# Self-attention queries and keys of a decoder layer: padded projection against packed projection and copies into place

## The chip, the cores and the metric

The kernel runs on one core of one Trainium2 chip. The metric is the device time of one execution in microseconds (us); smaller is better. Engines are named TensorE (PE, with its weight loads as PEld), VectorE (DVE), ScalarE (ACT), GpSimd (POOL) and SyncE (SP). SP computes nothing here: it issues all plain DMA transfers, in the order of its program. POOL issues the indirect ones.

## The reference, cut to what matters

One pre-norm decoder layer on 8 batches of 112 tokens with 256 features: causal self-attention with 16 heads of 16 features, cross-attention to 375 context rows with a mask, and a mixture of 8 experts with a gated linear-attention scan. What the change touches is this:

```python
q = (x @ Wq + bq).reshape(B, S, H, Dh).transpose(0, 2, 1, 3)   # S = 112, H = 16, Dh = 16
k = (x @ Wk + bk).reshape(B, S, H, Dh).transpose(0, 2, 1, 3)
v = (x @ Wv + bv).reshape(B, S, H, Dh).transpose(0, 2, 1, 3)
scores = jnp.einsum('bhqd,bhkd->bhqk', q, k) / jnp.sqrt(jnp.float32(Dh))
scores = jnp.where(causal[None, None], scores, jnp.float32(-jnp.inf))
attn = jax.nn.softmax(scores, axis=-1)
h = jnp.einsum('bhqk,bhkd->bhqd', attn, v)
```

Here x is the layer norm of the layer's input. After it come the output projection, the cross-attention (`xattn`) and the experts (`ffn`), which the change leaves as they are.

## The kernel before, in words

Everything of one batch is on chip. The work is cut into *stages*; a stage is a handful of instructions of one engine for one batch, one attention unit or one tile of expert rows. The class `Plan` (L116 to L449) lists the stages with a duration, a rank, the stages they need, and for some an earliest time `at`, and simulates five in-order engines (T for TensorE, V, A, P, S for SyncE) in Python when the kernel is built. At each step it takes the stage that can start first, and among equals the one of lowest rank (`COST`, `BIAS` and `SLACK`, L41 to L100, hold durations, shifts of ranks and a tolerance). The outcome is one list of stages for each engine, `order`, and a PSUM bank for each TensorE stage. The engines' programs, `@blk.sync` (L671), `@blk.tensor` (L758), `@blk.vector` (L1064), `@blk.scalar` (L1446) and `@blk.gpsimd` (L1611), are written by walking these lists. The plan's times matter for the order alone. At run time each engine executes its list strictly in order and waits on semaphores.

The self-attention part of batch b has these stages:
- V and P `stats`, V `xn`: layer norm (L1166 to L1175, L1633 to L1635). T `xnT` (L766) and A `xnT` (L1459): its transpose, features on partitions.
- T `qp` and T `kp`: the projections of queries and keys, features on the output's partitions. A head has 16 features, but the attention reads each head from a slot of 32 partitions of its own (TensorE's operands for head j start at partition 32j), with a constant in row 16 of the slot that carries the row maximum through the matmul. So the host pads the weights to 4 x 4 x 32 = 512 columns, and a projection is 4 groups of 128 columns times 2 halves of the contraction, 8 `matmul` calls that the profile counts as 16 instructions. All matmuls carry line L763 and all transposes L766, the helpers' lines; the projections are those of `ps<-xnT,wqk`.
- V `qp` (L1190) and V `kp` (L1197): PSUM to `qT` and `kT`, scaled, with bias. Both are 128 x 448, and both tiles have two buffers, by b % 2.
- T `v` and V `v` (L1206): the values, not padded.
- Two units of 8 heads, stages named with ("s", b, h): T `S` (mask `ps<-cmb,idb`, then `ps<-kT,qT`), V `max` (L1246), T `mT`, V `q2` (L1225), T `st` (mask `ps<-cmT,idb`, then `ps<-q,kT`), A `exp` (L1476), T `pv` (`ps<-pT,va`), A `oT`. An `S` and an `st` hold four of the eight PSUM banks each.
- T `nrm`, `onT`, `oproj` and their copies: the output projection.

The cross-attention has four units ("c", b, g) for each batch, with `cxT`, `cxp`, and the masks `mkb` and `mkT` that POOL makes from `mki` and `mti` (L1665, L1670); T `cross_q` projects its queries (`ps<-xnT,bdq`). The list `UNITS` fixes the order of units: the six self units of batches 0 to 2, then for each b three cross units of b, both self units of b + 3, and the last cross unit of b.

SP's program (L671 to L755) has two parts. The first is a fixed prelude, L693 to L724: the loads of the first two batches of x, constants, `wqk` in two halves (L695, L698), the other weights, context and mask of the first batches, and last `nwc` (L722) and one row of zeros to HBM (L724). It is in the order of the code; the plan knows nothing of it. Only then comes `for what, t in order["S"]`: the next masks (`ldmask`, L676 and L677), contexts (`ldctx` L682, `ldctxT` L690), zeroing of a scratch tensor (`zero`, L734), the experts' weights (`later`, L741), and later `kd` and `out`. A mask is loaded into the one buffer after POOL has used the last one.

Of the kernel before, what the change touches and what calls it, by code (L numbers as in the profile page):

```python
# [4 lines left out]
NB, S, D, NK = 8, 112, 256, 375  # L5
# [76 lines left out]
        "ones": (1.34, 1.34), "pad": (0.86, 0.83), "qTf": (0.69, 0.66), "qg": (0.74, 0.74),  # L82
        "qgf": (0.69, 0.66), "scatter": (2.22, 2.19), "set": (1.72, 1.69), "stats0": (0.87, 0.87),
        "stats1": (0.89, 0.88), "stats2": (0.86, 0.83), "xn0": (0.72, 0.72), "xn1": (0.72, 0.72)},
    "S": {"kd": (0.35, 0.35), "out": (0.3, 0.3), "ldmask": (0.75, 0.75), "ldctx": (0.35, 0.35), "ldctxT": (1.3, 1.3), "zero": (0.4, 0.4),
        "later": (0.4, 0.4)},
}
BIAS = {
    "T": {"G": -83, "Sc": -420, "Ss": -736, "cb": 287, "cnt": 238, "fT": 168, "fo": 911, "inf": 154,
          "kTx": -101, "kp": 131, "nrm1": 23, "okx0": -319, "okx1": -63, "onT0": 80, "oproj1": 92, "ovx0": 70,  # L90
          "ovx1": -382, "pkf": 86, "pvs": 205, "pvx": 17, "qTx": 271, "qgT": -181, "qp": -112, "siT": 83,
# [7 lines left out]
}  # L99
SLACK = {"T": 0.15, "V": 0.1, "A": 0, "P": 0.3, "S": 0}  # L100
# [14 lines left out]

class Plan:  # L116
# [1715 lines left out]
```

## Time and profile before

| what | us |
|---|---|
| median of 3 runs | 482.72 |
| lowest, highest | 481.85, 485.2 |
| the profiled execution, its time | 485.7 |
| its span, first to last instruction | 483.8 |
| mean granted TensorE clock | 0.982 of full |

The profile is one execution. Its span is 1.9 us shorter than its time. The attention takes roughly the first 250 us, the experts and the scan the rest. Busy times are sums of the spans of instructions in each engine; a wait shows as idle time before an instruction, in square brackets in the timeline, with what ended it. In rows of DMA issues on SP ("SPq") the duration is that of the issuing command on SP, not of the transfer.

### The profile page before, as it was taken

How to read it: one execution, taken by the hardware profiler on the slowest of the kernel's cores; microseconds unless marked ns; L12 is line 12 of the kernel's file. 1: busy time of each engine (PE TensorE's matmuls, PEld its weight loads, DVE VectorE, ACT ScalarE, POOL GpSimd, SP SyncE). 2: the span in 40 equal slices, each digit the busy share in tenths (PEclk: the TensorE clock that was granted, in tenths of full speed). 3: DMA queues.
4: the chain of work that ended last, by engine and by line, in shares of the span. 5: the costliest groups of instructions: out<-in, count | busy, mean ns of one | idle time of the engine just before them, and what ended most of it. 6: DMA issues, size and time to landing. Idle time of an engine off the chain costs nothing.

```text
span 483.8 us, 13296 instructions
## 1 busy us (share of the span) xinstructions
PE 459.2 (95%) x4852; PEld 346.8 (72%) x4852; DVE 309.9 (64%) x1008; ACT 241.1 (50%) x660; POOL 183.2 (38%) x240
## 2 busy tenths in 40 slices
PE   4897999999989999998989999899999999999997
PEld 4786777777856866775666666667576679888886
DVE  4565455666856556678796456897755468777564
ACT  1131234334124344543446687767787766656562
POOL 7336012313934222054242126835642135533320
PEclk9999799999969999999999999999999999999999
DMA  8862355776710403022221134344724231121201
GB/s 223 204 133 98 116 172 161 216 227 167 231 58 30 103 3 67 29 40 61 38 56 60 47 124 151 122 152 136 247 70 161 93 127 39 50 85 33 67 11 58
DMA packets 30640, 51.63 MB, mean 107 GB/s; under 512 B 3425, under 2 KB 21602, under 8 KB 30578
## 3 DMA queue, kind: packets, MB, share of 16 engines
q1 hardware_dynamic: 27138, 39.64, 27.3%
q0 software_dynamic: 3440, 11.15, 8.3%
q8 instruction: 41, 0.67, 0.6%
q14 instruction: 21, 0.17, 0.1%
HBM read 29.28 MB, written 21.50 MB: 105 GB/s over the span
## 4 chain that ended last, share of the span: by engine, by line
PE 76%; DVE 7%; SPq 5%; DMA 4%; POOL 4%; issue 3%; ACT 2%; DVEq 0%; POOLq 0%; ACTq 0%
PE ps L763 67%; PE ps L766 8%; DMA kv<-kd_d,idk 2%; SPq L690 2%; DMA mti<-in_maskT 1%; SPq L710 1%; ACT pT L1476 1%; POOL st L1635 1%; DVE y L1272 1%; POOL W L1716 1%; DVE jnk L1241 1%; SPq L722 1%; DMA xbo<-in_x 1%; SPq L717 0%; POOL st L1633 0%
## 5 line engine op out<-in xcount | busy, mean ns | idle before, releaser
L1476 ACT ACTIVATE pT<-ps 125x672 f32<-125x672 f32 (+1 forms) x96 | 61.4, 667 | 88.4 <-PE ps L763 86.6
L763 PE MATMUL ps<-wm,xsT 128*128 x232 | 83.6, 491 | 1.9 <-DVE kd L1356 1.9
L1241 DVE CUSTOM_DVE_ANT_0 jnk<-ps,mkb 112x375 bf16<-112x375 f32 x128 | 63.1, 545 | 25.2 <-PE ps L763 24.8
L763 PEld LDWEIGHTS ps<-wm,xsT 128*128 128x128 f32 x232 | 40.7, 190 | 24.4 <-issue 22.1
L1701 POOL DMA_INDIRECT xs<-xs_d,idg x29 | 28.3, 977 | 43.0 <-PE ps L766 35.2
L763 PE MATMUL ps<-xnT,wqk 128*128 128x112 f32 x256 | 34.8, 296 | 1.1 <-ACT xnT L1459 1.1
L763 PEld LDWEIGHTS ps<-xnT,wqk 128*128 128x128 f32 x256 | 33.5, 211 | 2.9 <-ACT pT L1476 1.1
L763 PE MATMUL ps<-cxT,cqT 32*112 32x375 f32 x256 | 29.9, 537 | 2.4 <-ACT pT L1476 1.0
L763 PE MATMUL ps<-q,cxT 32*125 32x112 f32 x768 | 30.4, 287 | 0.0
L763 PEld LDWEIGHTS ps<-q,cxT 32*125 32x125 f32 x768 | 24.6, 187 | 7.8 <-issue 7.8
L1665 POOL TENSOR_SCALAR mkb<-mki 112x375 bf16<-112x375 int32 x8 | 12.2, 1520 | 40.9 <-DVE mxz L1241 38.0
L1353 DVE SCALAR_TENSOR_TENSOR kd<-ps,u 128x512 f32<-128x512 f32 x29 | 19.9, 688 | 11.5 <-ACT u L1535 11.2
L1246 DVE TENSOR_REDUCE mxz<-ps 112x2 f32<-112x224 f32 x64 | 21.1, 384 | 9.5 <-PE ps L763 9.5
L1531 ACT ACTIVATE u<-ps 128x512 f32<-128x512 f32 x29 | 17.3, 595 | 18.0 <-PE ps L763 17.3
L1574 ACT ACTIVATE okb<-okb,sm 112x64 f32<-112x64 f32 x64 | 21.4, 339 | 9.0 <-DVE sm L1398 8.9
L763 PE MATMUL ps<-mkT,idb 125*125 125x336 bf16 x128 | 24.5, 315 | 1.1 <-DVE mxz L1241 0.9
L763 PE MATMUL ps<-pT,cxp 125*32 125x112 f32 x768 | 25.4, 267 | 0.0
L1739 POOL DMA_INDIRECT kv<-kd_d,idk x16 | 15.4, 961 | 26.3 <-PE ps L763 24.0
L763 PEld LDWEIGHTS ps<-pT,cxp 125*32 125x32 f32 x768 | 17.8, 111 | 10.0 <-issue 6.8
L1746 POOL TENSOR_TENSOR qg<-okb,dc 112x256 f32<-112x256 f32 x16 | 12.0, 750 | 31.3 <-ACT okb L1574 31.3
L1684 POOL DMA_INDIRECT xs_d<-y,idu x16 | 16.2, 1015 | 15.6 <-DVE idu L1328 12.1
L763 PEld LDWEIGHTS ps<-mkT,idb 125*125 125x125 bf16 x128 | 16.3, 139 | 7.4 <-issue 2.4
(233 smaller groups left out, 1068.4 us busy)
## 6 DMA issues: line engine op xcount, KB each, us to landing
kd_d<-kd SPq DMA_DIRECT2D x29, 384.0 KB, 2.5
xs_d<-xs SPq DMA_DIRECT2D x8, 896.0 KB, 6.6
wm<-in_wmoe SPq DMA_DIRECT2D x8, 768.0 KB, 4.5
cxT<-in_ctxT SPq DMA_DIRECT2D x32, 93.8 KB, 3.4
cx<-in_ctx SPq DMA_DIRECT2D x8, 375.0 KB
mki<-in_mask SPq DMA_DIRECT2D x8, 164.1 KB
mti<-in_maskT SPq DMA_DIRECT2D x8, 164.1 KB
wqk<-in_wqk SPq DMA_DIRECT2D x2, 512.0 KB, 5.0
```

The lines of the kernel that those rows point to most:

```text
L763: return e.matmul(o, l, r, start=start, stop=stop)
L766: return e.transpose(o, i, ident[0:n, 0:n])
L1241: e.tensor_tensor_reduce(jnk[:, j % 2, :], ps[0:S, bk, 0:NK], mkb[:, b % 2, :], 1.0, -3e38, ALU.add, ALU.max, mxz[:, n % 2, 0, c:c + 1]).t ...
L1246: e.tensor_reduce(mxz[:, n % 2, :, c], ps[0:S, bk, 0:2 * S].rearrange("p (g n) -> p g n", g=2), axis=X, op=ALU.max).then_inc(v_mx, 1)
L1353: e.scalar_tensor_tensor(kd[:, t % RD, 0:512], ps[:, slot["pkf", t][0], 0:512], 0.0, u[:, r, :], ALU.min, ALU.subtract).then_inc(v_ls, 1)
L1476: e.activation(pT[0:w, n % RP, 2 * i:2 * i + 2, 0:m], ps[0:w, b0:b1 + 1:b1 - b0, 0:m], ACT.Exp).then_inc(a_pT, 1)
L1531: e.activation(u[:, r, :], ps[:, slot["pkf", t][0], 0:512], ACT.Abs).then_inc(a_sp, 1)
L1574: last = e.activation(w, w, ACT.Exp, bias=s4[:, h:h + 1], accum_out=s4[:, 4 + h:5 + h])
L1665: e.tensor_scalar(mkb[:, b % 2, :], mki[:, :], 0.0, -1e20, ALU.is_equal, ALU.mult).then_inc(p_mkb, 1)
L1684: e.indirect_dma_start(out=xs_d.ap(), out_offset=bass.IndirectOffsetOnAxis(ap=idu[:, k, b:b + 1], axis=0), in_=y[:, b % RY, :], in_offset= ...
L1701: e.indirect_dma_start(out=xs[:, t % RX, :], out_offset=None, in_=xs_d.ap(), in_offset=bass.IndirectOffsetOnAxis(ap=idg[:, t:t + 1], axis= ...
L1739: e.indirect_dma_start(out=kv[:, t % RK, :], out_offset=None, in_=kd_d[g].ap(), in_offset=bass.IndirectOffsetOnAxis(ap=idk[:, b, j:j + 1], ...
```

## The change

1. **Unpadded projections.** The weights `wqk` lose their padding: 256 columns for queries and 256 for keys. One T stage `qk` replaces `qp` and `kp`: 2 x 2 x 2 = 8 `matmul` calls into one bank. One V stage `qk` with two instructions writes a new tile `flat` (two buffers), in which head i of 8 has rows 16i to 16i + 15.
2. **Copies into place.** A new S stage `lay` carries the rows of each head to its slot in `qkT` (`qT` and `kT` are now its two halves) by 8 DMAs from SBUF to SBUF, each 16 partitions with 4 rows of 112 floats. It waits for V `qk` of its batch and, from batch 2 on, for the `q2` and `st` of the self unit that last read the buffer. T `S` of self units waits for `d_lay` in place of `v_qp` and `v_kp`.
3. **Slots.** V `slots` sets the constants of the unused rows once at the start: two memsets over `qkT`. Padding rows 17 to 31 of keys are now ones, and meet zeros in the queries.
4. **Plan.** `COST` and `BIAS` are new in nearly every entry, `SLACK` of V goes from 0.1 to 0, and the plan charges TensorE 0.09 when two stages in a row use the array in different tilings (`modes`, `SWITCH`). `at` of the projections is 7.5 and of `v` 12.0 (before: 9.0, 12.0 and 16.0). SP's prelude stays as it is but for the smaller `wqk` and bias.

The core of the diff:

```diff
-        "V": ... "kp": (0.54, 0.62), "qp": (0.54, 0.62)
+        "V": ... "slots": (2.0, 2.1), "qk": (0.66, 0.74)
+        "T": ... "qk": (1.79, 1.95)
+    "S": {"lay": (3.6, 3.6), ...
-SLACK = {"T": 0.15, "V": 0.1, "A": 0, "P": 0.3, "S": 0}
+SLACK = {"T": 0.15, "V": 0, "A": 0, "P": 0.3, "S": 0}
+STARTS = {"S": "row", "at": "half", "tm": "half", "pv": "column"}
+ENDS = {"S": "row", "st": "row", "at": "half", "tm": "half", "pv": "column"}
+SWITCH, SHUN = 0.09, 0
...
-    LANDS = {"gx": 2.6, ... "ldmask": 3.5, ...
+    LANDS = {"lay": 2.6, "gx": 2.6, ... "ldmask": 4.0, ...
...
+        add("V", ("slots", 0), 2.0, -1000, at=0.7)
...
-            self.pair("qp", b, 1.8, 0.63, r, x, [("V", ("q2", ("s", b - 2, 1))), ("P", ("bq", 0))], at=9.0)
-            self.pair("kp", b, 1.8, 0.63, r + 1, x, [("T", ("st", ("s", b - 2, 1)))], at=12.0)
-            self.pair("v", b, 0.9, 0.43, r + 2, x + [("T", ("qp", b)), ("T", ("kp", b))], [("T", ("pv", ("s", b - RA, 1)))],
-                      at=16.0)
+            add("T", ("qk", b), 1, r, x, ("V", ("qk", b)), at=7.5)
+            add("V", ("qk", b), 1, r, [("T", ("qk", b)), ("P", ("bq", 0)), ("S", ("lay", b - 2))])
+            add("S", ("lay", b), 1, r, [("V", ("qk", b)), ("V", ("q2", ("s", b - 2, 1))), ("T", ("st", ("s", b - 2, 1)))])
+            self.pair("v", b, 0.9, 0.43, r + 2, x + [("T", ("qk", b))], [("T", ("pv", ("s", b - RA, 1)))], at=12.0)
...
+                turn = SWITCH if eng == "T" and modes(stage)[0] != mode else 0.0
+                at = max(t, clock[eng] + SLACK[eng] + SHUN * turn)
...
-        wqk = sbuf(att, "wqk", [128, 2, 2, 512])
+        wqk = sbuf(att, "wqk", [128, 2, 2, 256])
+        flat = sbuf(att, "flat", [128, 2, 2, 2, S])
-        qT = sbuf(att, "qT", [128, 2, 4, S])
-        kT = sbuf(att, "kT", [128, 2, 4, S])
+        qkT = sbuf(att, "qkT", [128, 2, 2, 4, S])
+        qT, kT = qkT[:, :, 0, :, :], qkT[:, :, 1, :, :]
...
             for what, t in order["S"]:
+                if what == "lay":
+                    e.wait_ge(v_qk, 2 * t + 2)
+                    if t == 0:
+                        e.wait_ge(v_cst, 2)
+                    elif t >= 2:
+                        e.wait_ge(v_q2, turn["s", t - 2, 1] + 1)
+                        e.wait_ge(t_ST, turn["s", t - 2, 1] + 1)
+                    for i in range(8):
+                        e.dma_start(qkT[32 * (i % 4):32 * (i % 4) + 16, t % 2, :, i // 4:4:2, :],
+                                    flat[16 * i:16 * i + 16, t % 2, :, :, :]).then_inc(d_lay[t % 2], 16)
...
+                elif what == "qk":
                     e.wait_ge(a_xnT[0], b + 1)
+                    for w in range(2):
+                        if b == 0:
+                            e.wait_ge((l_wq, l_wk)[w], 16)
+                        for g in range(2):
+                            for t in range(2):
+                                last = mm(ps[:, bk, S * (2 * w + g):S * (2 * w + g) + S], wqk[:, w, t, 128 * g:128 * g + 128],
+                                          xnT[:, 0, t, :], t == 0, t == 1)
+                    last.then_inc(t_qk, 1)
...
-                        e.wait_ge(v_qp, b + 1)
-                        e.wait_ge(v_kp, b + 1)
+                        e.wait_ge(d_lay[b % 2], 128 * (b // 2 + 1))
...
+                elif what == "slots":
+                    e.memset(qkT[:, :, 0, :, :], 0.0).then_inc(v_cst, 1)
+                    e.memset(qkT[:, :, 1, :, :], 1.0).then_inc(v_cst, 1)
...
+                    elif b >= 2:
+                        e.wait_ge(d_lay[b % 2], 128 * (b // 2))
+                    e.wait_ge(t_qk, b + 1)
+                    e.scalar_tensor_tensor(flat[:, b % 2, 0, :, :], cols(bk, 2, S), 0.25,
+                                           bq4[:, :].unsqueeze(2).to_broadcast([128, 2, S]), ALU.mult, ALU.add).then_inc(v_qk, 1)
+                    e.tensor_tensor(flat[:, b % 2, 1, :, :], ps[:, bk, 2 * S:4 * S].rearrange("p (a n) -> p a n", a=2),
+                                    bqk[:, 2:4].unsqueeze(2).to_broadcast([128, 2, S]), ALU.add).then_inc(v_qk, 1)
```

## Rows read from the trace of the kernel before

**Rows 1.** The page, parts 1 and 4: busy time; the chain that ended last

```profile
PE 459.2 (95%) x4852; PEld 346.8 (72%) x4852; DVE 309.9 (64%) x1008; ACT 241.1 (50%) x660; POOL 183.2 (38%) x240
PE 76%; DVE 7%; SPq 5%; DMA 4%; POOL 4%; issue 3%; ACT 2%; DVEq 0%; POOLq 0%; ACTq 0%
```

**Rows 2.** Windows: stretch, length, busy of PE PEld DVE ACT POOL, granted clock, DMA share, GB/s

```profile
12.00:24.00 12.00, 10.59 (x114) 9.24 (x114) 6.50 (x19) 1.33 (x3) 3.92 (x7) 1.00 0.87 207
42.00:45.00 3.00, 1.37 (x9) 0.96 (x7) 0.27 (x1) 0.00 (x0) 2.75 (x8) 1.00 0.48 145
45.00:48.00 3.00, 1.38 (x8) 1.23 (x9) 2.29 (x8) 0.61 (x2) 1.88 (x4) 0.84 0.06 20
48.00:51.00 3.00, 3.00 (x28) 2.71 (x31) 0.95 (x3) 0.54 (x1) 1.30 (x4) 0.50 0.00 0
51.00:54.00 3.00, 3.00 (x23) 1.92 (x20) 1.17 (x5) 0.98 (x2) 0.00 (x0) 0.52 0.15 49
134.00:137.00 3.00, 0.68 (x6) 0.39 (x6) 2.67 (x3) 0.69 (x3) 1.93 (x3) 0.80 0.37 124
140.00:143.00 3.00, 3.00 (x11) 2.35 (x12) 1.05 (x6) 0.14 (x1) 1.52 (x1) 0.50 0.03 5
45.00:240.00 195.00, 187.35 (x2585) 137.46 (x2586) 124.92 (x445) 73.44 (x168) 63.58 (x82) 0.96 0.37 106
```

**Rows 3.** Timeline of TensorE: start, duration, line, operation, count; the projections and their neighbours

```profile
6.73 6.75 PE L763 MATMUL ps<-xnT,wqk 128*128 128x112 f32 x32 [0.54 <-ACT xnT L1459]
14.29 0.56 PE L763 MATMUL ps<-cmb,idb 112*112 112x224 bf16 x4 [0.81 <-DVE kT L1197]
...
16.48 1.12 PE L763 MATMUL ps<-wv,xnT 128*112 128x256 f32 x4
...
18.58 2.01 PE L763 MATMUL ps<-xnT,wqk 128*128 128x112 f32 x16 [0.60 <-ACT xnT L1459]
...
77.02 1.95 PE L763 MATMUL ps<-xnT,wqk 128*128 128x112 f32 x16
78.81 0.55 PE L763 MATMUL ps<-cmT,idb 112*112 112x224 bf16 x4
```

**Rows 4.** Timeline of SP's queue: start, duration of the issuing command, line

```profile
11.02 4.29 SPq L710 DMA_DIRECT2D bdv<-in_wxv  x1
...
27.58 2.80 SPq L722 DMA_DIRECT2D nwc<-in_bself  x1
30.42 0.29 SPq L724 DMA_DIRECT2D xs_d<-xs  x1
30.76 0.45 SPq L676 DMA_DIRECT2D mki<-in_mask  x1
...
117.53 1.75 SPq L690 DMA_DIRECT2D cxT<-in_ctxT  x4
```

**Rows 5.** DMA issues: KB each, us from issue to landing

```profile
kd_d<-kd SPq DMA_DIRECT2D x29, 384.0 KB, 2.5
xs_d<-xs SPq DMA_DIRECT2D x8, 896.0 KB, 6.6
...
out<-xbo SPq DMA_DIRECT2D x8, 112.0 KB, 1.8
...
nwc<-in_bself SPq DMA_DIRECT2D x1, 1.0 KB, 9.2
```

**Rows 6.** The chain that ended last, by time: start, us, what

```profile
27.58 2.80 SPq L722
31.25 7.08 DMA mti<-in_maskT
38.41 1.50 POOL mkb L1665
```

**Rows 7.** Tile qT: its VectorE copies; who waited for them

```profile
L1190 DVE SCALAR_TENSOR_TENSOR qT<-ps,bq x8: 615/625/625, 10.6 to 164.7; 128x448 f32<-128x448 f32 x8
```

More of the change, by code:

```diff
@@ L85 @@
-    "S": {"kd": (0.35, 0.35), "out": (0.3, 0.3), "ldmask": (0.75, 0.75), "ldctx": (0.35, 0.35), "ldctxT": (1.3, 1.3), "zero": (0.4, 0.4),
-        "later": (0.4, 0.4)},
[3 rows of a table added]
+        "kTx": (0.19, 0.36), "kp": (1.77, 1.95), "logits": (1.32, 1.51), "mTc": (0.15, 0.31),
[3 rows of a table added]
+        "pvc": (0.62, 0.78), "pvs": (0.43, 0.59), "pvx": (0.86, 1.03), "qTx": (0.76, 0.92),
+        "qgT": (0.19, 0.36), "qk": (1.79, 1.95), "regs": (0.5, 0.5), "siT": (0.19, 0.36),
+        "stc": (1.43, 1.59), "sts": (0.98, 1.14), "stx": (0.89, 1.07), "tm": (0.48, 0.65),
@@ new lines @@
+        "v": (0.86, 1.03), "x": (0.22, 0.38), "xnT0": (0.25, 0.36), "xnT1": (0.25, 0.41), "yT": (0.2, 0.38)},
+    "V": {"slots": (2.0, 2.1),
+        "am": (0.53, 0.62), "combine0": (0.34, 0.42), "combine1": (0.6, 0.69), "consts": (0.5, 0.58),
+        "cum": (0.17, 0.25), "drn": (0.33, 0.42), "fin": (0.34, 0.42), "fn": (0.4, 0.48), "hz": (0.6, 0.69),
[15 rows of a table added]
+        "cross_q": (0.43, 0.54), "dec": (0.53, 0.66), "dre": (0.36, 0.47), "e": (1.32, 1.43),
+        "es": (0.31, 0.42), "expc": (0.61, 0.73), "exps": (0.43, 0.54), "fT": (0.25, 0.36),
+        "fs": (0.92, 1.03), "kTx": (0.24, 0.36), "oTc": (0.15, 0.26), "oTs": (0.25, 0.36),
[7 rows of a table added]
+        "ones": (1.35, 1.35), "pad": (0.85, 0.83), "qTf": (0.69, 0.66), "qg": (0.76, 0.73),
+        "qgf": (0.69, 0.66), "scatter": (2.27, 2.24), "set": (1.73, 1.7), "stats0": (0.87, 0.87),
+        "stats1": (0.91, 0.88), "stats2": (0.84, 0.84), "xn0": (0.75, 0.73), "xn1": (0.76, 0.73)},
@@ L87 @@
+    "S": {"lay": (3.6, 3.6), "kd": (0.35, 0.35), "out": (0.3, 0.3), "ldmask": (0.75, 0.75), "ldctx": (0.35, 0.35), "ldctxT": (1.3, 1.3),
+          "zero": (0.4, 0.4), "later": (0.4, 0.4)},
 }
 BIAS = {
-    "T": {"G": -83, "Sc": -420, "Ss": -736, "cb": 287, "cnt": 238, "fT": 168, "fo": 911, "inf": 154,
-          "kTx": -101, "kp": 131, "nrm1": 23, "okx0": -319, "okx1": -63, "onT0": 80, "oproj1": 92, "ovx0": 70,
-          "ovx1": -382, "pkf": 86, "pvs": 205, "pvx": 17, "qTx": 271, "qgT": -181, "qp": -112, "siT": 83,
[6 rows of a table removed]
+    "T": {"R": -2462, "Sc": -484, "Ss": -135, "at": -138, "cb": 228, "cnt": 162, "combine0": 225, "fo": 2042,
+          "inf": 121, "kTx": -252, "nrm0": 118, "nrm1": 29, "okx0": 199, "onT1": 44, "oproj0": 211,
+          "oproj1": 72, "ovx1": -194, "pkf": 242, "pvx": -283, "qTx": -509, "qgT": -693, "regs": 388, "siT": 38,
+          "stx": 271, "tm": -349, "v": 186, "x": -702, "xnT0": -202},
@@ L113, in kind, with modes @@
     return what
+STARTS = {"S": "row", "at": "half", "tm": "half", "pv": "column"}
+ENDS = {"S": "row", "st": "row", "at": "half", "tm": "half", "pv": "column"}
+SWITCH, SHUN = 0.09, 0
+def modes(stage):
+    return STARTS.get(stage[0], "full"), ENDS.get(stage[0], "full")
 class Plan:
@@ L119 @@
            "VT": 0.146, "VV": 0.0, "PA": 0.1, "PT": 0.15}
-    LANDS = {"gx": 2.6, "gk": 2.8, "scatter": 3.0, "kd": 2.5, "ldmask": 3.5, "ldctx": 3.0, "ldctxT": 4.0}
+    LANDS = {"lay": 2.6, "gx": 2.6, "gk": 2.8, "scatter": 3.0, "kd": 2.5, "ldmask": 4.0, "ldctx": 3.0, "ldctxT": 4.0}
     UNIT = ("S", "max", "mT", "q2", "st", "exp", "pv", "oT")
@@ L397, in run @@
     def run(self):
-        clock = {e: 0.0 for e in "TVAPS"}
+        clock, mode = {e: 0.0 for e in "TVAPS"}, "full"
         parts = self.parts
@@ L428, in run @@
                         continue
-                key = (max(t, clock[eng] + SLACK[eng]), parts[k][1], t, parts[k][4])
+                turn = SWITCH if eng == "T" and modes(stage)[0] != mode else 0.0
+                at = max(t, clock[eng] + SLACK[eng] + SHUN * turn)
+                t = max(t, clock[eng] + turn)
+                key = (at, parts[k][1], t, parts[k][4])
                 if best is None or key < best[0]:
@@ L721, in _ @@
             e.dma_start(wqm[:, :, :], wq_moe.rearrange("(t p) n -> p t n", p=128)).then_inc(l_wg, 16)
-            e.dma_start(nwc[:, :], bself[:, 8:10]).then_inc(l_wg, 16)
+            e.dma_start(nwc[:, :], bself[:, 4:6]).then_inc(l_wg, 16)
             e.wait_ge(p_set, n_set)
@@ L725, in _ @@
             for what, t in order["S"]:
-                if what == "ldmask":
+                if what == "lay":
[8 more added lines that the diff above has]
+                                    flat[16 * i:16 * i + 16, t % 2, :, :, :]).then_inc(d_lay[t % 2], 16)
+                elif what == "ldmask":
                     load_mask(t)
@@ L750, in _ @@
                     e.dma_start(out[t], x2[:, t, :]).then_inc(d_out, 16)
+            for i in range(2):
+                e.wait_ge(d_lay[i], 128 * (NB // 2))
             for i in range(RD):
@@ L779, in _ @@
                     tr(ps[:, bk, S:2 * S], xn[:, k, 128:256], S).then_inc(t_xnT[k], 1)
-                elif what in ("qp", "kp"):
-                    w = 0 if what == "qp" else 1
-                    if b == 0:
-                        e.wait_ge((l_wq, l_wk)[w], 16)
+                elif what == "qk":
                     e.wait_ge(a_xnT[0], b + 1)
-                    for g in range(4):
-                        for t in range(2):
-                            last = mm(ps[:, bk, S * g:S * g + S], wqk[:, w, t, 128 * g:128 * g + 128], xnT[:, 0, t, :],
-                                      t == 0, t == 1)
-                    last.then_inc((t_qp, t_kp)[w], 1)
+                    for w in range(2):
[6 more added lines that the diff above has]
+                    last.then_inc(t_qk, 1)
                 elif what == "v":
@@ L1183, in _ @@
                                   ).then_inc(v_cst, 1)
-                elif what == "qp":
+                elif what == "qk":
                     if b == 0:
```

66 lines of the change are left out of this document (18 added, 48 removed), and 56 rows, old and new, of tables (BIAS, COST).

## The prediction

> **What bounds the kernel now.** I read the page's busy times first, then the chain, then the windows, then the timelines of TensorE and of SP. TensorE is busy 459 of 483.8 us and the chain that ended last runs on it for 76% [rows 1]. From 45 to 240 us, where nearly all the rest of the attention lies, it is busy 187 of 195 us, with VectorE at 125 [rows 2]. So an instruction taken from TensorE there is worth about its own length. There are two holes. One at 43 to 47 us: the windows 42 to 45 and 45 to 48 show 1.4 busy us each, 3.2 lost, and then the granted clock is 0.50 (1.2 GHz), about 0.84, 0.50 and 0.52 in three windows [rows 2]. At half clock 3 us do the work of 1.5, so these windows lose some 0.5, 1.5 and 1.5 us, of which I count 3.0. The other is at 134 to 146 us, 2.3 us idle and then half clock, some 7 us in all. The chain shows where the first comes from: SP issues its prelude until 30.4 us, the mask of batch 1 is issued after it and lands after 7.1 us at 38.3, and POOL, which works in order, turns to the layer norms only after that mask [rows 4, 6]. So TensorE has no room, and SP's prelude is on the chain already (SPq 5% of it) [rows 1].
>
> **What is removed.** One projection of 16 instructions holds TensorE from 77.02 to 78.81, 1.79 us start to start [rows 3]. A batch had two and now has one of the same size: 1.8 us less, eight times 14.4. VectorE had two copies of 0.62 us a batch [rows 7]; it gets two of half the columns. I take 0.35 each, so 0.5 us less a batch, at nothing: TensorE is late in that stretch, not VectorE, and if it were late there, this would be a further gain of up to 4 us. The two memsets of `slots` lie ahead of VectorE's first statistics, in idle time. Of the loads, 512 KB go; at the 207 GB/s of the second window [rows 2] that is 2.5 us of the prelude's transfers at most, and nothing if the number of packets sets the pace, which stays the same. I take the middle, 1.3 us.
>
> **What is added: the first copy, which is the price of the change.** SP executes in order, and `lay` of batch 0 stands behind the whole prelude. The prelude's commands do not take their usual 0.44 us each: one takes 4.29 and the last load 2.80 [rows 4], while DMA is busy 0.87 of the time [rows 2]. I read this as SP waiting for room in a full queue. The last load's command ends at 30.4, the zero row's at 30.7. With 1.3 us less, `lay` begins at 29.4. Its 8 commands cost as much as those of the context, 4 in 1.75 us [rows 4]: 3.5 us, to 32.9. Then the landing. No row shows a copy from SBUF to SBUF. From below the nearest row is `out`, 112 KB, 1.8 us from issue to landing; from above `nwc`, 9.2 us from the start of a command that itself took 2.8, so 6.4, with bulk loads still ahead of it [rows 4, 5]. The commands at 32 us stand behind less than `nwc` did, and I take 3.3 us: the first `S` starts at 36.2, with 33.5 and 40 as ends. Before it started at 14.29 [rows 3]. That is 21.9 us later.
>
> At this place the Trainium skill, page "DMA: Bandwidth & Descriptors", section "Why small descriptors are slow (HBM only)", says that transfers from SBUF to SBUF don't suffer the loss that small rows have with HBM. The copies' rows are 448 bytes. By that rule their landing would be near the low end and the sum 2.7 us smaller; no row here shows it. The section "Issuing engines are not separate DMA queues" of the same page speaks against the change: all plain transfers end in the same 16 engines. The 7.1 us of the mask behind the prelude agree with it.
>
> **What fills the wait.** TensorE is in order too. By the new `at` times and needs, its list has ahead of the first `S`: both layer norms' transposes, `qk` and `v` of batches 0 and 1. Of that, before, the following stood after 14.3 us: both projections of batch 1 (3.6 us at two times 1.8), two `v` of 0.9 and a transpose of 0.3, together 5.7. It can not go further, since batch 2's layer norm is planned at 18 us and stands on VectorE behind the row maxima of the first unit, which wait for the same `S`. So TensorE stands still from about 16 us to 36.
>
> **After the wait.** From the first `S` to the end were 483.8 - 14.3 = 469.5 us. Off this go 5.7 (done ahead) and six batches' projections, 6 x 1.8 = 10.8. To it comes the clock: after the hole at 43 us seven us ran at half clock, and the first 32 projection instructions of the run took 6.75 us where 32 later ones take 3.6 [rows 2, 3]; a stand-still of 20 us will end so too: 3.5 us. The hole at 43 us and its clock, 4.1 + 3.0 = 7.1 us, I let go: nothing holds POOL up that long once everything is 20 us late. Its mask of batch 1 is now issued behind `lay` of batches 0, 1 and 2, at about 48 us, is used at 52 and done by 55 (1.5 + 1.3 us of POOL, as [rows 6] shows for the first), and the statistics that stood behind it feed `cross_q` at 60; TensorE's own work (29.1 us from 14.3 to 43.4, where the busy part of the window 42 to 45 ends, less 5.7 done ahead and 1.8 of batch 2, plus 3.5 for the clock) reaches that point at 61. This cover is thin, 1 us. In batches 3 to 7 `lay` takes 3.5 + 2 us where nothing else moves, and 6.6 more behind a zeroing of 896 KB [rows 5]. Units of cross-attention lie between, so most is hidden; I charge 2.0 us for all five. If that cover were gone, it would be about 3 us a batch, 15 in all.
>
> **The sum.** 36.2 + 469.5 - 5.7 - 10.8 + 3.5 - 7.1 + 2.0 = 487.6 against a span of 483.8: 3.8 us more. The profiled execution took 485.7, 3.0 above the median of the three; a difference carries over, so 482.7 + 3.8 = 486.5 us. The new order of everything else I price at 0, with 6 us to either side: it moves every wait, and the one at 134 us (7 us) shows what one place is worth. About 1%, 4.8 us, is what a measurement here can tell from no change.
>
> **Rivals.**
> - *The new order closes the second hole too.* For it: the new plan knows a cost of turning the array between tilings, and its durations are nearer to the trace. With the 7 us of that hole gone and the copies landing at the low end (2.7 us), 486.5 - 9.7 = 476.8. Against: the hole ends in a wait of VectorE and POOL, which the change hardly touches.
> - *The mask is late again, slower.* This is the one on the other side. SP's list is in order: `ldmask` of batch 1 stands behind `lay` of batch 2, which waits for the second unit of batch 0. If the copies land at 38 or later, or batch 0's units run slowly at half clock, the mask comes after 55 us and POOL holds the layer norms as before. The price is the hole and its clock, 7.1 us that I let go, and 1 us of lateness: 494.6. It decides from the 1 us of cover above. The row of 7.1 us for the same mask speaks for it; that the loads of the prelude are done by then, against.
> - *The freed time is not on the path.* If the stages of batches 3 to 7 are set by VectorE or by banks, five times 1.8 us turn to idle time, half of it lost: 491. Against: 187 of 195 us busy.
> - *The copy does not stand behind the prelude.* If SP had room earlier, the first `S` came 3 us later than before and the seven later batches gave 12.6 us: 473. Against stands the order of SP's program.
>
> **How the numbers follow.** The forecast case gets 0.45, the closed second hole 0.20, the late mask 0.25, freed time off the path 0.06, an early copy 0.04. Within the forecast case 6 us of order and 3 of landing to either side put 0.25 within 1%, 0.18 above and 0.02 below. The closed hole is faster but for 0.02; the early copy is faster; the late mask is slower but for 0.02, the fourth slower but for 0.02. Sums: faster 0.18 + 0.04 + 0.02 = 0.24, same 0.25 + 0.02 + 0.02 + 0.02 = 0.31, slower 0.18 + 0.23 + 0.04 = 0.45. The range runs from just under the closed hole, 475, to the late mask with 4 us of order on top, 499. The forecast case alone: 479 to 493.
>
> **What would show it.** Right: SP's timeline has the first eight copies at 29 to 33 us; the first `kT,qT` matmul starts at 34 to 39 us with an idle time of about 20 us before it, ended by a DMA; the granted clock is 0.50 for some us after it; TensorE's busy time is lower by 13 to 15 us; no hole follows between 50 and 70 us. Wrong: a first `S` before 25 us (the queue was not full), a full clock after the wait, more than 3 us of idle time ahead of `S` in batches 3 to 7, a TensorE busy time that is down by less than 10 us, or a scan stretch that alone moves by over 6 us, in which case the new order and not the copies made the result.

## The result and the profile after

The changed kernel takes 498.88 us (median of 10 runs, 497.09 to 500.95) beside 483.69 us for the kernel before in the same comparison (480.12 to 487.55): a ratio of 1.033 [1.029, 1.036], 15.2 us more. The profiled execution took 499.34 us with a span of 497.4 us. The kernel before varies more from one execution to the next: in the 19 runs of the next comparison it took 479.2 to 487.6 us, the longer ones at a lower mean granted clock (0.993 down to 0.979), and its profiled execution, 485.7 us at 0.982, is among the longer.

The page of the changed kernel, parts 1, 4 and 6 (busy times; the chain that ended last; the copies, KB each and us from issue to landing):

```profile
PE 452.8 (91%) x4724; PEld 335.1 (67%) x4724; DVE 300.8 (60%) x1010; ACT 240.7 (48%) x660; POOL 183.3 (37%) x240
...
PE 75%; issue 5%; SPq 5%; DMA 5%; DVE 4%; POOL 3%; ACT 2%; POOLq 0%; ACTq 0%; DVEq 0%
...
qkT<-flat SPq DMA_DIRECT2D x64, 28.0 KB, 2.0
```

TensorE has 128 matmul records fewer, as it should, but is busy only 6.4 us less [rows 1] over a span that is 13.6 us longer: its idle time went from 24.6 to 44.6 us. The page does not say where; the timelines do.

SP's timeline, changed kernel:

```profile
26.81 2.77 SPq L738 DMA_DIRECT2D nwc<-in_bself  x1
29.63 0.31 SPq L740 DMA_DIRECT2D xs_d<-xs  x1
30.05 25.57 SPq L750 DMA_DIRECT2D qkT<-flat  x24
55.66 1.01 SPq L692 DMA_DIRECT2D mki<-in_mask  x1
```

TensorE's timeline, changed kernel:

```profile
17.92 1.91 PE L791 MATMUL ps<-wv,xnT 128*112 128x256 f32 x4
37.59 0.96 PE L791 MATMUL ps<-cmb,idb 112*112 112x224 bf16 x4 [17.75 <-DMA qkT<-flat]
...
42.71 3.73 PE L791 MATMUL ps<-xnT,wqk 128*128 128x112 f32 x16
...
52.75 2.04 PE L791 MATMUL ps<-xnT,wqk 128*128 128x112 f32 x16
...
322.39 0.99 PE L791 MATMUL ps<-W,r 112*128 112x224 f32 x4 [0.47 <-issue]
323.22 0.86 PE L791 MATMUL ps<-r,W 112*112 112x4 f32 x8
...
329.81 0.41 PE L794 MATMUL ps<-cst,xs 128*128 128x128 f32 x2 [3.04 <-DMA xs<-xs_d,idg]
...
339.90 0.41 PE L794 MATMUL ps<-cst,xs 128*128 128x128 f32 x2 [2.20 <-DMA xs<-xs_d,idg]
```

The copies' own rows, tile `qkT` of the changed kernel (command ns min/median/max and the stretch; then the landing), and the row of the waits:

```profile
L750 SPq DMA_DIRECT2D qkT<-flat x64: 586/595/1642, 30.1 to 160.7; - x64
...
DMA to landing us min/median/max: 1.9/2.0/4.0
```

```profile
PE ps L791 <- DMA qkT<-flat: 17.8, 1, 17.8
```

The first `S` comes at 37.59 where it came at 14.29 [rows 3], behind the prelude as forecast, and the first whole projection after it takes 3.73 us, a later one 2.04. In SP's second `qkT` row 24 commands of three batches are joined, with the wait for `lay` of batch 2 inside them; the mask of batch 1 follows at 55.66.

The windows, changed kernel (columns as in [rows 2]):

```profile
37.50:40.50 3.00, 2.91 (x28) 2.17 (x28) 0.74 (x3) 0.00 (x0) 0.00 (x0) 0.50 0.21 42
43.50:46.50 3.00, 3.00 (x16) 3.00 (x16) 0.63 (x3) 0.00 (x0) 2.90 (x2) 0.50 0.03 5
49.50:60.00 10.50, 10.50 (x162) 8.46 (x160) 6.06 (x18) 2.90 (x7) 0.81 (x2) 1.00 0.23 55
60.00:255.00 195.00, 188.50 (x2821) 135.14 (x2815) 135.18 (x524) 81.71 (x186) 75.35 (x98) 1.00 0.43 121
...
315.00:330.00 15.00, 11.49 (x48) 7.25 (x48) 11.58 (x47) 9.16 (x18) 4.71 (x6) 1.00 0.32 113
330.00:345.00 15.00, 12.80 (x35) 7.85 (x34) 4.72 (x17) 4.61 (x10) 6.98 (x8) 0.66 0.26 87
```

The attention is dense after the wait: no gap from 49.5 to 60 us, and from 60 to 255 the clock is at its upper level throughout (0.96 in the like stretch before, [rows 2]). A second loss sits in the experts, for which the prediction has only the 0 of its new order: 3.5 and 2.2 us idle in two windows, and a clock of 0.66 in the latter.

To see in which stage time is lost or won I read the end of the same instruction in both traces (n-th instance, so that a changed order within a stage matters little):

| instruction of VectorE | before | after | shift | e1_w_late | e3_early_w_late |
|---|---|---|---|---|---|
| `q` copy 0 of 48 (first unit) | 18.2 | 43.5 | +25.3 | 43.3 | 22.9 |
| `q` copy 18 | 114.9 | 132.9 | +18.0 | 133.4 | 117.9 |
| `q` copy 22 | 146.3 | 149.1 | +2.8 | 149.6 | 134.2 |
| `q` copy 26 | 166.7 | 166.6 | 0.0 | 167.2 | 151.7 |
| last of 8 `y` (ends the attention) | 299.8 | 300.3 | +0.5 | 300.8 | 285.4 |
| `kd` copy 0 of 29 (first expert tile) | 259.8 | 265.8 | +6.0 | 266.4 | 250.9 |
| `kd` copy 14 | 326.9 | 329.0 | +2.1 | 329.8 | 314.3 |
| `kd` copy 16 | 337.0 | 346.9 | +9.8 | 337.6 | 322.1 |
| `kd` copy 24 | 375.1 | 394.5 | +19.4 | 384.5 | 369.5 |
| last `oo` copy | 475.5 | 489.0 | +13.5 | 478.7 | 464.1 |

The 25 us of the start are given back by the middle of the attention, 15 of them between copies 18 and 22, where the kernel before has its hole at 134 us [rows 2]. The hole is a part of these 15 only: without it (the sixth experiment) the kernel before goes from copy 18 to copy 22 in 24.6 us, with it in 31.4, the changed kernel in 16.2. What the late copies themselves cost is not given back: e3, which has them early, stays 15 to 16 us ahead of e1 from copy 18 on. The attention as a whole ends 0.5 us later than before, and at `kd` copy 14, the 15th of 29 expert tiles, the changed kernel is 2.1 us late, close to the forecast of 3.8. The result is made after it. (The further 9.6 us between copies 16 and 24 stand in e1 too, which goes from 0.6 us behind the kernel before to 9.4, and are mostly gone at the last `oo`, 3.2: the tiles come later against the rest of the work there.)

GpSimd's timeline there, changed kernel:

```profile
315.58 1.03 POOL L1726 DMA_INDIRECT xs<-xs_d,idg  x1 [0.30 <-issue]
324.25 1.69 POOL L1741 TENSOR_SCALAR W<-cst,pos 112x224 f32<-112x224 f32 x2 [7.64 <-issue]
326.02 0.66 POOL L1744 TENSOR_TENSOR W<-W 112x224 f32<-112x224 f32 x1
326.89 1.06 POOL L1726 DMA_INDIRECT xs<-xs_d,idg  x1 [0.22 <-issue]
333.01 1.68 POOL L1741 TENSOR_SCALAR W<-cst,pos 112x224 f32<-112x224 f32 x2 [5.06 <-PE ps L791]
334.78 0.66 POOL L1744 TENSOR_TENSOR W<-W 112x224 f32<-112x224 f32 x1
335.59 1.08 POOL L1726 DMA_INDIRECT xs<-xs_d,idg  x1 [0.15 <-issue]
```

POOL stands 7.64 us before `W` of batch 4 and 5.06 us before that of batch 5; the gathers of the next expert tiles (`xs<-xs_d,idg`) are behind them in its list, and TensorE waits for exactly these (3.04 and 2.20 us above). What `W(4)` waits for is in the code, L1736 to L1738: `W` has a ring of RQ = 3 buffers, and it may be written only when both readers of three batches earlier are done, `inf` and `qTx` of TensorE. `inf(1)` starts at 322.39 (`ps<-W,r`) and ends with the row behind it (`ps<-r,W`) at 324.1; `W` starts at 324.25. The idle time's label "issue" names no releaser, so the matching times and the code have to be put together. The plan lists only one of the two needs (L326: `("T", ("qTx", b - RQ))`), so its simulation thinks that `W(4)` can go early. In the kernel before, the plan's order happened to put each `inf` ahead (`inf(1)` ends at 322.3, `W(4)` starts at 337.1), and the missing entry had no effect.

### The profile page after: what moved, and what is told of

Read it like the earlier page. It is cut to its first block, busy times and chain, and to the rows that moved or that the text cites. A ratio compares the mean times of both kernels' runs of the same rounds, so it can differ in the third digit from the quotient of the medians.

```text
span 497.4 us, 13084 instructions
## 1 busy us (share of the span) xinstructions
PE 452.8 (91%) x4724; PEld 335.1 (67%) x4724; DVE 300.8 (60%) x1010; ACT 240.7 (48%) x660; POOL 183.3 (37%) x240
## 4 chain that ended last, share of the span: by engine, by line
PE 75%; issue 5%; SPq 5%; DMA 5%; DVE 4%; POOL 3%; ACT 2%; POOLq 0%; ACTq 0%; DVEq 0%
PE ps L791 66%; PE ps L794 9%; DMA kv<-kd_d,idk 2%; DMA xs<-xs_d,idg 1%; SPq L706 1%; ACT pT L1501 1%; POOL W L1741 1%; SPq L750 1%; SPq L726 1%; DMA qkT<-flat 1%; SPq L738 1%; DMA xbo<-in_x 1%; DMA kd_d<-kd 1%; POOL xs L1726 0%; SPq L733 0%
## 5 line engine op out<-in xcount | busy, mean ns | idle before, releaser
L791 PE MATMUL ps<-wm,xsT 128*128 x232 | 87.3, 513 | 0.0
L1266 DVE CUSTOM_DVE_ANT_0 jnk<-ps,mkb 112x375 bf16<-112x375 f32 x128 | 64.4, 544 | 17.5 <-PE ps L791 17.5
L791 PEld LDWEIGHTS ps<-wm,xsT 128*128 128x128 f32 x232 | 43.0, 198 | 28.6 <-issue 26.0
L1378 DVE SCALAR_TENSOR_TENSOR kd<-ps,u 128x512 f32<-128x512 f32 x29 | 19.9, 687 | 25.2 <-ACT u L1560 19.7
L791 PE MATMUL ps<-cxT,cqT 32*112 32x375 f32 x256 | 28.8, 517 | 3.4 <-ACT pT L1501 2.6
L1484 ACT ACTIVATE xnT<-ps 128x224 f32<-128x224 f32 x16 | 5.7, 359 | 45.9 <-PE ps L794 45.7
L1658 POOL TENSOR_SCALAR st<-st 112x1 f32<-112x1 f32 x16 | 3.7, 231 | 64.4 <-DVE st L1195 64.4
L791 PE MATMUL ps<-cmb,idb 112*112 112x224 bf16 x64 | 9.9, 280 | 19.0 <-DMA qkT<-flat 17.8
L1599 ACT ACTIVATE okb<-okb,sm 112x64 f32<-112x64 f32 x64 | 21.4, 337 | 10.7 <-DVE sm L1423 10.7
L791 PE MATMUL ps<-xnT,wqk 128*128 128x112 f32 x128 | 21.0, 333 | 1.2 <-ACT xnT L1484 1.1
```

The source lines that it names most:

```text
L791: return e.matmul(o, l, r, start=start, stop=stop)
L1266: e.tensor_tensor_reduce(jnk[:, j % 2, :], ps[0:S, bk, 0:NK], mkb[:, b % 2, :], 1.0, -3e38, ALU.add, ALU.max, mxz[:, n % 2, 0, c:c + 1]).t ...
L1378: e.scalar_tensor_tensor(kd[:, t % RD, 0:512], ps[:, slot["pkf", t][0], 0:512], 0.0, u[:, r, :], ALU.min, ALU.subtract).then_inc(v_ls, 1)
L1599: last = e.activation(w, w, ACT.Exp, bias=s4[:, h:h + 1], accum_out=s4[:, 4 + h:5 + h])
```

## The experiments

The times are medians; each ratio is to the kernel before, run beside it. Differences to the changed kernel are between medians of different comparisons, in which the kernel before took 482.78 to 484.13 us (483.69 beside the changed kernel), so that about 1 us of each is open.

**1. `e1_w_late`: the two `W` where their buffers are free.** The changed kernel, POOL's list only:

```diff
+        late = [("W", 4), ("W", 5)]
+        pool = [s for s in order["P"] if s not in late]
+        at = pool.index(("gx", 18)) + 1
+        order["P"] = pool[:at] + late + pool[at:]
```

> The changed kernel with only two stages of POOL's list, W of batches 4 and 5, moved behind the gather of tile 18; every other list and bank as it is. Theory W (the hole at 316 to 340 us comes from POOL standing in W(4) and W(5) for TensorE's inf(1) and inf(2), a wait that the plan does not list, while the gathers of the expert rows stand behind): the 7.6 and 5.1 us of POOL's wait no longer hold the gathers, TensorE's 5.2 us of waiting for gathers go and so do some 5 us of half clock, so 8 to 12 us less than the changed kernel's 498.9: 487 to 491. Rival R (the stage is late by its order in general, and W merely stands beside it): within 2 us of 498.9.

489.36 us, 1.017 [1.013, 1.021]: 9.5 us less than the changed kernel, as expected. GpSimd's timeline and the same two windows, e1_w_late:

```profile
322.74 0.94 POOL L1730 DMA_INDIRECT xs<-xs_d,idg  x1 [0.91 <-PE ps L798]
325.05 1.68 POOL L1745 TENSOR_SCALAR W<-cst,pos 112x224 f32<-112x224 f32 x2 [1.37 <-issue]
```

```profile
315.00:330.00 15.00, 14.26 (x64) 9.63 (x63) 12.18 (x49) 10.19 (x23) 7.53 (x9) 1.00 0.45 153
330.00:345.00 15.00, 14.68 (x59) 9.39 (x58) 9.79 (x37) 10.60 (x22) 9.21 (x11) 1.00 0.54 180
```

TensorE gets 4.7 us more done in these 30 us by busy time, and the second window runs at full clock. These two waits are 9.5 of the 15.2 us (10.3 by the spans of the two profiled executions).

**2. `e2_early`: the first copies early.** The changed kernel with `lay(0)` right behind the load of `wos` and `lay(1)` ahead of the load of x 4 to 7; the lists of all other engines as they are.

```diff
+            lay(0)
             load_ctxT(0)
...
+            lay(1)
             e.dma_start(xbo[:, 4:NB, :], xr[:, 4:NB, :]).then_inc(l_late, 16)
```

> The changed kernel with the copies of batch 0 issued on SP right after the load of wos and those of batch 1 right before the load of x for batches 4 to 7, in the prelude; no list changes. Theory Q (the first S waits for SP's prelude, and what it loses it loses for good): first S at 18 to 21 us in place of 37.6, no half clock at 38 to 46 us, and 10 to 17 us less than 498.9: 482 to 489. Rival (the wait is refilled later anyway, since the order was planned for an early first S and other waits take its place): less than 5 us.

485.81 us, 1.004 [1.000, 1.009]: 13.1 us less than the changed kernel, as expected, with the first `S` at 19.08.

**3. `e3_early_w_late`: both edits.**

> Both edits together. If the two costs are separate and add up: 18 to 29 us less than 498.9, 470 to 481, which is below the kernel before at 483.7. If they share the same time (one hides the other): no better than the better of the two by more than 3 us.

474.91 us, 0.983 [0.975, 0.991]: 24.0 less, where the two alone sum to 22.6. The causes add up, and without them the changed kernel beats the one before by 7.9 us (482.78 in that comparison). SP's and TensorE's timelines, e3_early_w_late:

```profile
11.25 5.21 SPq L721 DMA_DIRECT2D qkT<-flat  x8
```

```profile
17.93 0.56 PE L801 MATMUL ps<-cmb,idb 112*112 112x224 bf16 x4 [1.86 <-DMA qkT<-flat]
...
31.04 0.96 PE L801 MATMUL ps<-cmb,idb 112*112 112x224 bf16 x4 [2.64 <-DMA qkT<-flat]
31.93 1.10 PE L801 MATMUL ps<-qkT 32*112 32x112 f32 x16
```

The first `S` starts 19.7 us earlier than in the changed kernel. A rest of the copies' price stays: 1.86 and 2.64 us of waiting (5.2 us in three waits in all), and a half clock after the second (0.96 and 1.10 us where 0.56 and 0.66 are the full-clock times).

**4. `e4_old_tables`: the old durations and ranks for the new stages.** The old `COST`, `BIAS` and `SLACK`, `SWITCH` 0, `ldmask` 3.5; `qk`, `lay` and `slots` keep their durations.

```diff
-SWITCH, SHUN = 0.09, 0
+SWITCH, SHUN = 0.0, 0
```

> The changed kernel with the tables COST and BIAS, SLACK, the landing time of ldmask of the kernel before and no cost of switching, only the new stages' durations kept. Theory N (the new order, not the copies, made the late part slow): the first S stays at 37 to 38 us, W(4) no longer stands ahead of inf(1), and the time is 486 to 492. Rival C (the copies and their queue cost it all): 497 to 501.

511.94 us, 1.056 [1.048, 1.064]: a miss, and by 20 us. I had expected the order to be better without the new tables; it is 13 us worse. The half of the expectation on `W` came true: `inf(1)` ends at 347.9 and `W(4)` starts at 365.3. The windows, e4_old_tables:

```profile
130.00:134.00 4.00, 0.23 (x2) 0.08 (x3) 3.99 (x2) 0.98 (x2) 3.67 (x5) 0.76 0.39 157
134.00:140.00 6.00, 6.00 (x37) 3.76 (x38) 2.12 (x9) 0.72 (x2) 0.00 (x0) 0.50 0.00 0
```

A hole of 3.8 us and a half clock behind it are back, much as in the kernel before [rows 2]; VectorE is busy 3.99 of these 4 us with two instructions, and POOL beside it (the sixth experiment shows what that is). The loss is made in the attention: the last `y` ends at 314.2 in place of 300.3, 13.9 us later, and the last `oo` is still 12.6 us later. So "the new tables made a bad order" falls for the attention; for the experts this run decides little, since there it is 1.3 us quicker than the changed kernel though it doesn't have the wait of `W(4)`. It also says how much an order alone can move this kernel: 13 us.

**5. `e5_need`: the need told to the plan.** One entry in L326; everything is planned anew.

```diff
-        add("P", ("W", b), 2.4, r, [("T", ("qTx", b - RQ)), ...
+        add("P", ("W", b), 2.4, r, [("T", ("qTx", b - RQ)), ("T", ("inf", b - RQ)), ...
```

> The changed kernel with the missing need written into the plan: W of batch b needs inf of batch b - 3. The plan is made anew from it. Theory W: W(4) and W(5) move behind their inf by themselves, the hole at 316 to 340 us goes, and the time is that of the run with both moved by hand, 487 to 492. Rival (any new plan falls as it may, and the 9.5 us of the move by hand say nothing of it): outside 484 to 495.

496.76 us, 1.027 [1.019, 1.036]: a miss as a whole; the time lies where the rival had it, outside 484 to 495. At the place itself it did what was expected: `kd` copy 16 ends at 336.6 instead of 346.9, copy 28 at 403.9 instead of 414.8. Then the new list loses it in the last 40 us: up to the 11th of 16 `oo` copies it is level with e1 (451.5 and 451.9), the last one comes at 483.5 where e1 has 478.7, and its span is 6.2 us longer. The windows of the last 13 us of each span, first e5_need, then e1_w_late:

```profile
480.00:493.00 13.00, 6.48 (x31) 3.99 (x30) 2.46 (x6) 1.33 (x5) 0.55 (x1) 0.65 0.09 26
```

```profile
474.00:487.00 13.00, 9.54 (x59) 7.05 (x57) 4.40 (x11) 3.62 (x13) 0.66 (x1) 1.00 0.18 54
```

A true entry in a greedy plan repairs its place and reshuffles the rest. What slows the tail is open.

**6. `e8_before_fold`: the second hole of the kernel before.** It was gone after the change, and no longer there to look at, so I went to the kernel before. In that kernel VectorE's `y` of a batch and the four instructions of POOL's folds 6 and 7 (weights of the experts) run side by side. VectorE's timeline, then GpSimd's, kernel before:

```profile
132.44 3.64 DVE L1272 TENSOR_SCALAR y<-xbo,st 112x256 f32<-112x256 f32 x1
```

```profile
132.39 3.54 POOL L1654 TENSOR_SCALAR wm<-wm,nwc 128x768 f32<-128x768 f32 x4
```

The edit moves folds 6 and 7 behind `mkb(4)` in POOL's list of the kernel before, by lines like those of the first experiment.

> The kernel before, with folds 6 and 7 of the experts' weights moved on POOL's list behind the mask of batch 4; nothing else moves. Theory F (the hole at 134 to 146 us comes from VectorE's y instruction, 3.64 us beside four folds on POOL where it takes 0.41 alone, and the half clock after it): y takes 0.4 us, no half clock at 136 to 146 us, 4 to 7 us less than 483: 476 to 479. Rival (the hole has another cause or is made up later): within 2 us of 483.

478.77 us, 0.989 [0.980, 0.997], 4.7 us below the median of the kernel before in that comparison (483.48); the interval leaves 1 to 10 us. VectorE's timeline and the windows, e8_before_fold:

```profile
132.93 0.41 DVE L1276 TENSOR_SCALAR y<-xbo,st 112x256 f32<-112x256 f32 x1
```

```profile
134.00:140.00 6.00, 6.00 (x99) 4.41 (x92) 3.75 (x18) 2.59 (x8) 1.97 (x2) 1.00 0.27 91
140.00:146.00 6.00, 6.00 (x74) 4.10 (x77) 4.38 (x19) 3.35 (x9) 5.27 (x6) 1.00 0.06 19
```

The same instruction takes 0.41 us in place of 3.64, and the hole is gone. The rows read as a wait for the whole run of folds and not as slower work: `y` ends at 136.08, 0.15 us after the last fold, and in e4, where it takes 4.53 us beside six fold instructions, it ends at 133.81, again 0.15 us after them. VectorE's other instructions beside folds are not held: in the kernel before the copy to `kT` at 127.90 takes its usual 0.62 us and the statistics of `xbo` at 130.82 take 0.43. The hole was not a property of the attention but a coincidence in the list; the changed kernel's list breaks it up (its folds end at 151.1, the next `y` starts at 159.1), that of e4 has it again.

**7. `e7_twice`: what the freed TensorE time is worth.** The kernel of the third experiment with the projection's matmuls issued twice, so that TensorE has the old amount of work and everything else is new.

```diff
-                        for g in range(2):
+                        for g in (0, 1, 0, 1):
```

> The kernel with early copies and W moved (474.9), its projection matmuls of queries and keys issued twice into the same places, so that TensorE has the work of the padded projections again and all else stays. Theory (TensorE sets the time, a freed 1.8 us is worth 1.8 us): 6 to 8 batches times 1.8, 10 to 15 us more, 485 to 490. Rival (freed time turns to idle time): less than 7 us more.

485.47 us, 1.004 [1.000, 1.009], 10.6 us above e3: within the expected 10 to 15. The second projection is worth 1.3 us a batch on the whole against 1.8 of its own length. Part of the difference is hidden in the copies' waits at the start: up to 55 us TensorE's waits of over 0.3 us (from the first `S` wait on) sum to 7.3 us in e3 and to 3.9 in e7, and no half clock follows the second one. What 1.8 us are worth in a batch without such a wait is not measured on its own.

**8. and 9. `e6_warm`, `e9_warm185`: the clock after the wait.** Constant matmuls ahead of the first `S`, 110 and then 185 of them, to keep TensorE busy while it waits:

```diff
+                            for _ in range(110):
+                                mm(ps[0:S, bks[0], 0:2 * S], idb[0:S, 0:S], cmb[:, :, :].rearrange("p a n -> p (a n)"))
```

Of the 110:

> The changed kernel with 110 matmuls of constants ahead of the first S, into the bank that S overwrites, so that TensorE is busy while it waits for the copies; the output is unchanged. If the half clock after the wait costs what I charged, 3.5 us (the trace shows half clock from 37.6 to about 46.5, so up to 4.5): granted clock 1.00 from 37.6 on, and 3 to 5 us less than 498.9, 494 to 496. If the stretch after the wait is bound by something else: within 1.5 us of 498.9.

Of the 185:

> As the run with 110 matmuls ahead of the first S, which ended 7.8 us before the copies landed, so that the clock fell again; now 185, which at 0.097 us each last from 19 to 37 us. Clock theory: granted clock 1.00 from 37 us on, the first 12 exps of self units 3 to 4.5 us earlier against the first S than in the changed kernel. In the time of the whole the gain is 3 to 5 us, 494 to 496, if no wait further on takes it back; the run with 110 lost 5 us between the 28th and the 35th exp, for which I have no cause, and if it does so again the whole is at 498 to 501. Rival (the half clock after a wait is not what delays the first units): first exps less than 1 us earlier.

500.88 us, 1.037 [1.028, 1.045], and 498.34 us, 1.027 [1.022, 1.033]: neither differs from the changed kernel's 498.88, and the gain of some 4 us that was expected isn't there. TensorE's timeline, e6_warm:

```profile
18.96 10.71 PE L791 MATMUL ps<-cmb,idb 112*112 112x224 bf16 x110
37.42 0.99 PE L791 MATMUL ps<-cmb,idb 112*112 112x224 bf16 x4 [7.75 <-DMA qkT<-flat]
```

The 110 end after 10.7 us and 7.75 us of idle time follow: the experiment did not keep TensorE busy and tells nothing of a clock kept up. TensorE's timeline and the windows, e9_warm185:

```profile
19.67 17.98 PE L791 MATMUL ps<-cmb,idb 112*112 112x224 bf16 x185
39.21 0.59 PE L791 MATMUL ps<-cmb,idb 112*112 112x224 bf16 x4 [1.55 <-DMA qkT<-flat]
```

```profile
24.00:39.00 15.00, 13.65 (x143) 13.43 (x141) 0.00 (x0) 0.00 (x0) 0.00 (x0) 1.00 0.56 116
40.00:46.00 6.00, 5.91 (x52) 4.78 (x47) 4.01 (x13) 0.36 (x1) 3.86 (x6) 0.53 0.12 24
```

With 185 the wait is filled but for 1.55 us, the first instructions run at full clock, and a little over 1 us later the clock is at its lower level for some 6 us all the same. The first `exp` comes 9.3 us after the first `S` in place of 10.4, so 1.1 us of the expected 3 to 4.5. The clock's share in the front's price could thus not be taken out on its own and stays argued, not shown. The ninth expectation starts from "5 us lost" between two `exp` of e6; the trace has no such loss: its 32 `exp` of the self-attention come 0 to 1 us earlier than those of the changed kernel, the last of both at 211.0.

**10. `e10_split`: the best version.** The kernel of e3 with four of the eight copies of batches 0 and 1 issued by ScalarE, so that the commands run side by side.

```diff
-                for i in range(8):
+                for i in range(4 if t < 2 else 8):
...
+                    if k == 0 and b < 2:
+                        ...
+                        for i in range(4, 8):
+                            e.dma_start(qkT[32 * (i % 4):32 * (i % 4) + 16, b % 2, :, i // 4:4:2, :],
```

> The kernel with early copies and W moved (474.9), half of the eight copies of batches 0 and 1 issued by ScalarE, which is idle then, and half by SP. If the first S waits for the series of 0.65 us commands (5.2 us for eight): the first S comes 2 to 3 us earlier and the time is 472 to 474. If the engines that carry the data set it, busy with the loads: first S less than 1 us earlier, and the time within 1 us of 474.9.

473.44 us, 0.978 [0.973, 0.983] over 5 rounds: 1.5 us below e3, in the expected 472 to 474 and within what the two comparisons leave open. The sign that was to go with it, a first `S` 2 to 3 us earlier, did not come. TensorE's timeline, e10_split:

```profile
14.91 3.57 PE L801 MATMUL ps<-xnT,wqk 128*128 128x112 f32 x16 [1.14 <-ACT xnT L1494]
18.32 1.03 PE L801 MATMUL ps<-wv,xnT 128*112 128x256 f32 x4
19.18 0.55 PE L801 MATMUL ps<-cmb,idb 112*112 112x224 bf16 x4
...
31.23 0.56 PE L801 MATMUL ps<-cmb,idb 112*112 112x224 bf16 x4 [1.59 <-DMA qkT<-flat]
```

The first `S` follows `v` without a wait, but 1.3 us later than in e3 (17.93); in e2, where SP issues all eight copies, it follows `v` without a wait too. Batch 0's last copy is issued at 13.65 in place of 15.86, and TensorE can't use it: its second projection takes 3.57 us in this execution and 2.01 in that of e3. For batch 1 the last copy is issued 5.8 us earlier (21.63 against 27.45), lands only after 9.5 us (3.9 at most in e3), and `S` starts at 31.23 where e3 has 31.04: there, beside the loads, it is not the issuing that sets the time, which is what the second theory said. What the split is worth on its own is open. By the medians of its comparison (484.13 for the kernel before) this version is 10.7 us under the kernel before, 10.5 by the ratio.

## Why the prediction was wrong

Direction and front were right, the size was not: +3.8 forecast, +15.2 measured. The forecast's balance holds for the attention alone (+0.5 at the last `y`), and there in part by luck: copies dearer and freed time cheaper than forecast were made up by a hole that closed against the forecast. The experts, from the last `y` to the last `oo`, take 188.7 us in place of 175.7, 13.0 more.

- **The step that failed is "the new order of everything else I price at 0, with 6 us to either side".** It holds 9.5 of the 11.4 us missed (e1). I priced an order by the size of one hole that I could see and took its middle for zero. What could be read blind is this: the diff replans everything, and wherever the code waits for something that the plan does not list, the old order may satisfy it by luck and the new one not. Setting the `wait_ge` lines of each stage against its `add` line would have shown L326 lacking `inf`; nothing in the trace of before could, since there the wait never showed.
- **The copies behind the prelude: right, and dearer.** `lay` begins at 30.05 (forecast 29.4; of the 1.3 us for the smaller load, 0.8 came). Its 8 commands take 5.2 us, 0.65 each (30.05 to 35.3), not 3.5: the term was sized by `cxT`, 0.44 each [rows 4], a load from HBM. The landing is 2.0 us by the median and 2.8 for the last of the first batch, against my 3.3. The first `S` was forecast at 36.2 and came at 37.59. What is late in front was said to cost 21.9 us at the start and to be partly made up; e2 and e3 put the price on the whole at 13 to 14.5.
- **The landing.** The Trainium skill, page "DMA: Bandwidth & Descriptors", section "Why small descriptors are slow (HBM only)", would have put the landing at the low end of my 1.8 to 6.4 us. The copies agree with it: rows of 448 bytes, 2.0 us by the median of all 64. The eight that the first `S` waited for, right behind the prelude's loads, took 2.5 to 3.3.
- **Half clock after the wait: right in kind, a little dearer.** Half clock lasts from 37.6 to about 46.5 us. About 9 us at half speed do the work of 4.5, so 4.5 us where I had 3.5, read off the windows; no run measures it on the whole.
- **The freed time: mis-sized.** I let it be worth its own length, 1.8 us a batch; e7 gives 10.6 for all eight, 1.3 each. "Down by 13 to 15 us" of busy time became 6.4: the projections' own went down by 13.8 (34.8 to 21.0 us, part 5 of the two pages), and others, half of it the experts' `ps<-wm,xsT` (83.6 to 87.3), went up.
- **The hole at 43 us: right.** Its price was added up wrongly: the sum takes 4.1 us of idle time where the two windows have 3.2 [rows 2]. It is gone, though the mask of batch 1 goes out at 55.66 and not at 48 us, so the rival of the late mask failed in its effect while its condition (the mask after 55) was met. The cover was wider than the 1 us I gave it; by how much no run shows.
- **The hole at 134 us: wrong.** I kept its 7 us in the sum and called its closing a rival of 0.20. It closed, worth 4.7 us (e8, with 1 to 10 us left open), through VectorE and POOL no longer running side by side there. I argued that the change "hardly touches" VectorE and POOL; a new order touches everyone.
- **The later copies: 2.0 charged, 0 measured.** After the first wait of 17.75 us TensorE never waits for `qkT` again: 17.8 us in one wait is the whole group.

The measured parts sum up like this: 9.5 (the unlisted need) + 14.5 (late first copies, e1 against e3) - 10.6 (freed time) - 4.7 (hole at 134 us) = 8.7. The other 6.5 us of the 15.2 are a remainder. No run takes it out, but the table says where it lies. The three terms of the attention come to -0.8 and the table has +0.5 there, so 1.3 are in the attention: the copies' latency that is left in e3 (first `S` at 17.93 against 14.29, three waits, a half clock behind the second) and the order. The experts are 13.0 us longer, 3.5 more than the need's 9.5, by the rest of the new order. The last 1.7 are no cost of the change: the profiled spans differ by 13.6 us where the medians differ by 15.2. The sum also takes e8, measured on the kernel before, to hold for the changed one.

## What to carry to other kernels

When a diff replans an order that is built from a list of needs, compare every wait in the code with the needs listed before pricing the order at zero: a need that is missing costs nothing until a plan uses the freedom it seems to give. A DMA put between two stages that were on-chip neighbours costs its queue first: read what the issuing engine has ahead of it in program order, and put the first instances by hand between the loads. And a loss in one place can cover a gain in another, so follow one instruction's instances through both traces before explaining the total; here +25 us at the start became 0 at a third of the span, and most of the result came from the experts, which the change did not touch but for their order.

## What was unexpected of the hardware

- A copy from SBUF to SBUF of 28 KB costs SP 0.65 us for each command (5.21 us for 8) where a load of 94 KB costs 0.44 [rows 4]; it lands after 2.0 us.
- TensorE's granted clock fell to its lower level (1.2 GHz, 0.53 on average in 40 to 46 us) a little over 1 us after 18 us of matmuls back to back and 1.55 us of idle time (e9_warm185). In that stretch the kernel's own work had begun; what brought the clock down, no run here tells.
- VectorE's `y` took 3.64 us beside four fold instructions of POOL and 0.41 us without them, and ended 0.15 us after the last of the four, which did not let it in between them; the four took 3.54 us beside it and 3.56 without (e8).
- In the first 13.5 us of the kernel before, 32 projection matmuls took 6.75 us [rows 3] in a stretch whose granted clock reads 1.00 (window 6.7 to 13.5); two later projections of 16 take 1.79 each from start to start. So the column doesn't show a slow start, and executions differ in how long it lasts: the second projection took 3.72 us in the changed kernel's and 2.01 in that of e3.
